# An eight-layer hybrid model: the first attention's loads split in halves over four groups, fewer raised semaphores, one weighing moved

## The edit

The load of every batch is in two halves of four pairs. For each next batch they are issued in quarters, one after the sends of each of the four groups of the current batch, each half with a semaphore of its own that counts through all batches; a half waits only for the four pairs whose place it takes. The stores of batches 2 and 3 now stand behind a quarter load. Only eight named semaphores are raised by 8 instead of 45. In the last shared batch `take` of the last expert stands before the second product of VectorE instead of after it.

```diff
+LOOPED = ("dve", "proj", "silu", "hidden", "down", "copied", "turned", "padded")
...
-                    if f == 1 and j > FRONT:
+                    if j > FRONT and f == (0 if kind == "shared" else 1):
                         take(j - 1)
...
+            def load_half(b, half, run):
+                lo = half * A_PAIRS // 2
+                load_parts(sp, loaded[half], b, run, qs, ks, parts_q, parts_k, lo, lo + A_PAIRS // 2)
...
             for g in range(GROUPS):
                 send_maxima(g)
+                nb, step = g // GPB + 1, g % GPB
+                if nb < B:
+                    if step == 0:
+
+                        sp.wait_ge(cut_stored[nb % 2].sem, cut_stored[nb % 2].at(PER_STORE * (nb // 2 + 1)))
+                    if step % 2 == 0 and nb >= 2:
+
+                        free = (nb - 2) * A_PAIRS + (step // 2 + 1) * A_PAIRS // 2
+                        sp.wait_ge(crossed.sem, crossed.at(6 * free))
+                    for run in ((0,), (1, 2))[step % 2]:
+                        load_half(nb, step // 2, run)
                 if g in (2, 3):
                     send_parts(g)
-                nb, step = g // GPB + 1, g % GPB
-                if nb < B and step < 2:
-                    if step == 0:
-
-                        sp.wait_ge(cut_stored[nb % 2].sem, cut_stored[nb % 2].at(PER_STORE * (nb // 2 + 1)))
-                    if step == 0 and nb >= 2:
-
-                        sp.wait_ge(crossed.sem, crossed.at(6 * A_PAIRS * (nb - 1)))
-                    for run in ((0, 1), (2,))[step]:
-                        load_parts(sp, loaded[nb % 2], nb, run, qs, ks, parts_q, parts_k)
...
-                    if p == 0:
-                        pe.wait_ge(ahead_half.sem, ahead_half.at(PER_LOAD))
-                    elif p == A_PAIRS // 2:
-                        pe.wait_ge(loaded[0].sem, loaded[0].at(PER_LOAD))
-                    elif p % A_PAIRS == 0:
-                        pe.wait_ge(loaded[batch(p) % 2].sem, loaded[batch(p) % 2].at(PER_LOAD * (batch(p) // 2 + 1)))
+                    half, first = divmod(p % A_PAIRS, A_PAIRS // 2)
+                    if first == 0:
+                        pe.wait_ge(loaded[half].sem, loaded[half].at(PER_LOAD * (batch(p) + 1)))
...
-        S = {name: Signal(nc, ctx, "s_" + name) for name in SIGNALS}
+        S = {name: Signal(nc, ctx, "s_" + name, LEAD if name in LOOPED else 0) for name in SIGNALS}
```

More of the change, by code:

```diff
@@ L2097, in decay_heads @@
                            "weighed", "a_weighed2", "a_valued", "a_normed", "a_oturned", "a_onormed"))
-        loaded, ahead_half = (S["loaded0"], S["loaded1"]), S["big"]
+        loaded = S["loaded0"], S["loaded1"]
         logs, tables, kept = S["chosen"], S["counted"], S["parted"]
@@ L2148, in _ @@
             sp.wait_ge(cut_stored[0].sem, cut_stored[0].at(PER_STORE))
-            for done, lo in ((ahead_half, 0), (loaded[0], A_PAIRS // 2)):
+            for half in range(2):
                 for run in range(len(RUNS)):
-                    load_parts(sp, done, 0, run, qs, ks, parts_q, parts_k, lo, lo + A_PAIRS // 2)
+                    load_half(0, half, run)
             for g in range(GROUPS):
                 send_maxima(g)
+                nb, step = g // GPB + 1, g % GPB
[7 more added lines that the diff above has]
+                        load_half(nb, step // 2, run)
                 if g in (2, 3):
                     send_parts(g)
-                nb, step = g // GPB + 1, g % GPB
-                if nb < B and step < 2:
-                    if step == 0:
-                        sp.wait_ge(cut_stored[nb % 2].sem, cut_stored[nb % 2].at(PER_STORE * (nb // 2 + 1)))
-                    if step == 0 and nb >= 2:
-                        sp.wait_ge(crossed.sem, crossed.at(6 * A_PAIRS * (nb - 1)))
-                    for run in ((0, 1), (2,))[step]:
-                        load_parts(sp, loaded[nb % 2], nb, run, qs, ks, parts_q, parts_k)
         @block.tensor
@@ L2501, in decay_heads @@
     for half in loaded:
-        half.passed(PER_LOAD * (B // 2))
-    ahead_half.passed(PER_LOAD)
+        half.passed(PER_LOAD * B)
     for s, n in ((expd0, 4), (scored, 3 * PAIRS), (maxed, 3 * PAIRS), (cut_ready, GROUPS), (turned, GROUPS), (rows_copied, GROUPS),
```

## The program it belongs to

```python
# layer 1: 16 heads of width 8
scores = einsum('bhqd,bhkd->bhqk', q, k) / sqrt(8)
scores = scores + causal - log1p(softplus(decay)[h] * log1p(distance))
y = softmax(scores) @ v;  x = x + y @ w_proj
# layers 2 and 4: 7 routed experts (top 2, limited capacity) and one shared
ye  = (silu(xe @ W1) * (xe @ W3)) @ W2          # per expert, on its slots
out = routed sum of gate * ye + (silu(h @ W1s) * (h @ W3s)) @ W2s
x = x + out
# layer 3: recurrent mixing; 5: attention; 6, 8: experts; 7: retention
```

## Where the time went without the edit

| what | value |
|---|---|
| median of 3 runs | 1615.46 us (1608.69 to 1619.09) |
| profiled execution | 1614.28 us, span 1612.4 us |
| mean granted TensorE clock | 0.914 |
| TensorE matmul busy | 1392.6 us (86%) |
| VectorE busy | 1000.7 us (62%) |
| ScalarE busy | 639.8 us (40%) |
| GpSimd busy | 404.0 us (25%) |

### Its profile

How to read it: one execution, slowest core, us unless ns; L and a number is a source line. 1 busy time by engine, 2 the same in 40 slices (tenths; PEclk the granted TensorE clock), 3 DMA queues, 4 the chain that set the end, 5 groups by cost and what they waited for, 6 DMA issues and landing times. The chain is left out here.

```text
span 1612.4 us, 21764 instructions
## 1 busy us (share of the span) xinstructions
PE 1392.6 (86%) x7738; PEld 781.1 (48%) x7738; DVE 1000.7 (62%) x1942; ACT 639.8 (40%) x1366; POOL 404.0 (25%) x424
## 2 busy tenths in 40 slices
PE   4598899889589868975999999998999888879998
PEld 2132233566334346652566666677344355653443
DVE  5587796733568956335899899954344565543444
ACT  3554455522134333221677777642422203224221
POOL 2243343336200014531443434401300001113000
PEclk9598999799799979996999999997999987959999
DMA  3221100601332151122111111102000010020000
GB/s 103 67 58 26 40 3 2 235 17 39 98 113 64 59 206 38 34 68 77 29 27 28 29 33 28 27 8 69 1 1 0 28 47 1 1 69 0 7 7 13
DMA packets 43272, 72.48 MB, mean 45 GB/s; under 512 B 10911, under 2 KB 23808, under 8 KB 41816
## 3 DMA queue, kind: packets, MB, share of 16 engines
q1 hardware_dynamic: 40484, 65.96, 13.4%
q0 software_dynamic: 2688, 5.21, 1.1%
HBM read 48.57 MB, written 14.29 MB: 39 GB/s over the span
## 5 line engine op out<-in xcount | busy, mean ns | idle before, releaser
L1889 ACT ACTIVATE prob<-sc,nmax 128x512 f32<-128x512 f32 (+3 forms) x256 | 131.5, 525 | 13.6 <-DVE nmax L1938 13.1
L2342 ACT ACTIVATE pt<-st 128x512 f32<-128x512 f32 (+1 forms) x192 | 90.2, 522 | 98.9 <-PE st L2253 59.4
L1950 DVE TENSOR_SCALAR prob<-prob,inv 128x512 f32<-128x512 f32 (+3 forms) x256 | 126.9, 548 | 3.4
L465 DVE TENSOR_TENSOR su<-sg,pu 128x512 f32<-128x512 f32 x78 | 53.7, 688 | 115.4 <-ACT sg L404 115.4
L1938 DVE TENSOR_REDUCE nmax<-sc 128x2 f32<-128x1024 f32 (+3 forms) x128 | 102.5, 821 | 33.5 <-PE sc L1840 32.6
L1899 ACT ACTIVATE probT<-tp 128x1024 f32<-128x1024 f32 (+1 forms) x96 | 84.7, 882 | 85.5 <-PE tp L1850 85.5
L340 PE MATMUL po<-hid,Wd 128*128 128x512 f32 x208 | 110.7, 614 | 7.6 <-DVE hid L469 7.6
L329 PE MATMUL pa<-xnT,Wg 128*128 (+1 forms) x208 | 110.5, 614 | 4.8 <-ACT su L392 4.1
L404 ACT ACTIVATE sg<-pa 128x512 f32<-128x512 f32 x78 | 46.6, 597 | 164.2 <-PE pg L333 164.2
L330 PE MATMUL pu<-xnT,Wu 128*128 (+1 forms) x208 | 109.2, 607 | 0.0
L1836 PE MATMUL sc<-kT,qT 64*128 64x128 f32 (+3 forms) x512 | 96.6, 475 | 4.5 <-POOL qT L1919 4.5
(11 more groups left out here) (347 smaller groups left out, 2818.5 us busy)
## 6 DMA issues: line engine op xcount, KB each, us to landing
vb<-v_rows SPq DMA_DIRECT2D x32, 256.0 KB, 5.2
shifted<-plain SPq DMA_DIRECT2D x128, 64.0 KB
outbox<-zeros SPq DMA_DIRECT2D x8, 512.0 KB, 6.4
back<-outbox SPq DMA_DIRECT2D x8, 512.0 KB, 5.9
Wg<-in_ff_wg SPq DMA_DIRECT2D x2, 1792.0 KB
Wu<-in_ff_wu SPq DMA_DIRECT2D x2, 1792.0 KB
Wd<-in_ff_wd SPq DMA_DIRECT2D x2, 1792.0 KB
rows_in<-xn SPq DMA_DIRECT2D x8, 256.0 KB, 5.3
```

Source lines behind the costliest of these rows:

```text
L1889: ins = nc.scalar.activation(prob[:, s % 3, e, at:at + w], sc[:, s % 2, e, at:at + w], ACT.Exp, bias=nmax[:, s % 3, e, i:i + 1], accum_out ...
L1950: ins = nc.vector.tensor_scalar(p, p, inv[:, s % 3, e, i:i + 1], None, ALU.mult)
L2342: nc.scalar.activation(pt[:, p % 2, e, u * T:u * T + w], st[:, n % 3, 0:w], ACT.Exp).then_inc(expd.sem, 1)
```

## A guess before measuring

The prediction took TensorE to bound the first attention, VectorE close behind, with late loads disturbing it. Terms of 17 us (loads), 5 us (weighing) and 2 us (opening) summed to 24 us, so 1591 us, between 1582 and 1604 us.

## On the chip

Change in run time: -1.6%.

The kernel takes 1588.8 us (median; 1588.43 to 1590.15) where it took 1615.2 us with the runs beside it: 26.4 us less, a ratio of 0.9842 with a 95% interval of 0.9809 to 0.9875, which is 20 to 31 us. The forecast was 1591 us. The profiled execution's span went from 1612.4 to 1587.2 us, 25.2 us less.

A forecast was written before the change was run, and what follows sets the result against it.

The forecast's parts named there:

- two waits of 6.8 and 6.5 us: First attention, loads of batches 2 and 3: TensorE's waits for row maxima should go, saving 9.4 + 8.6 = 18.0 us.
- the clock's dip: First attention's two disturbed stretches, at granted clocks 0.76 and 0.83: expected to go with the waits, within the 18.0 us.
- the loads' part: First attention: spreading each batch's load over four groups, a quarter in each, was to save net about 17 us.
- batch 1's wait of 2.2 us: First attention: a wait at batch 1, of which 2 us was counted as gain.
- new short waits: First attention: 3 us charged, for sends with about 1.6 us of slack and batch 1's halves ahead of stores.
- the strongest rival: First attention: a quarter load ahead of each of twelve sends costs about 2 us, 24 us, ending near 1620 us; no own chance.
- The net of 17 us: First attention: 18.0 us and 2 us of gains, against 3 us of charge, gave about 17 us.
- The weighing: End of each capacity layer: last expert's outputs weighed 3.0 us earlier, counted as 2.6 us a layer, 5.2 us for two.
- The opening: Kernel start: VectorE and ScalarE stand until 8.30 us for TensorE's queue raising fifteen semaphores; three left should save 2 us.
- The step that named the next bound: Kernel start: with fewer semaphores raised, the input should set the start, estimated at 6.2 us.

## Looking back

### Why the prediction was right

**The main cause: the small sends of row maxima no longer stand behind five sixths of a batch's load.** The forecast said 18.0 us from two waits of 6.8 and 6.5 us in the first attention. The loads alone, without the rest of the change, made the kernel 17.8 us faster (1596.12 against 1613.92 us), and in the changed kernel the two groups of pairs that had taken 21.10 and 20.30 us take 11.70 us each. The interval of the first of these two measurements is wide, 10 to 22 us less, but the trace of the loads alone says the same: layer 2 begins 18.0 us sooner.

The mechanism is an amount of bytes against a rate. Five sixths of a batch are 1.31 MB (four DMAs of 192 KB, four of 128 KB, at 1024 bytes a KB). From 116 us on the traffic ran at 105, 102, 67, 80 and 42 GB/s in stretches of 4 us, and it fell to 6 GB/s at 136 us: 1.58 MB, the whole batch, in 20 us, 79 GB/s. TensorE's wait for maxima sent from 123.49 us on ended at 136.09 us, with the load. TensorE ran out of other work at 129.3 us, 13.1 us after the load's first DMA (116.17 us), and at 79 GB/s some 1.04 MB drain in that, an estimate from these rows. The old 1.31 MB is over it; half a batch, 0.79 MB, and the change's quarter, 0.39 MB, are under it. The run that only moved the cut of the two-part load, from five repeats of a row and one to three and three, made the kernel 19.7 us faster (1594.20 against 1613.92 us), with the waits of over 6 us gone.

The estimate tells on which side of the line a cut lies, not how long the wait is. At 79 GB/s the 1.31 MB would be through 16.6 us after the first DMA and the wait would be 3.4 us, half of the 6.77 us measured. The two long waits ended 19.9 and 19.65 us after their load's first DMA, when the last sixth of the batch, issued behind the sends (127.62 us), had been moved as well, and in the last 4 us the DMA share was 0.11, under two of 16 engines. How much of that tail the order in the queue makes is open.

**What was not the main cause.** The half loads with semaphores of their own: the run with the cut at three and three had neither, and its layer 2 began 16.7 us sooner. Nor the few engines that a repeated load runs on. With one DMA for each repeat 8.2 engines were busy instead of 2.7 at 8 to 12 us after the load's start, yet the load and the wait behind it took 18.25 instead of 19.92 us. The waits fell from 6.8 and 6.5 only to 5.1 and 4.8 us, a new wait of 1.9 us came ahead of them, and the time was the same (1611.19 against 1611.06 us). With more packets in flight each took longer, 0.76 instead of 0.50 us on average for the 192 packets of 8 KB of this load; what holds the total at 80 to 90 GB/s is open. Whether another DMA queue for the sends would let them pass was not tried.

**The clock.** The forecast added the clock's dip to the waits, and that was right: a wait of 6.77 us cost its group 9.4 us. TensorE stood idle from 129.3 to 136.1 us, its granted clock was 0.50 of full speed, 1.2 of 2.4 GHz, in 132 to 142 us, and the other 2.6 us are work at that level: in this group TensorE was busy 14.31 us, for the same work that takes 11.63 us at full clock. With the waits gone the group runs at 1.00.

**Two terms of the loads' part were mis-sized, and nearly cancelled.** The forecast took back 2 us for batch 1's wait of 2.2 us. It is still there, with 2.24 us at 62.22 us: it is for the sends of the very first group, ahead of which no later load stands, and its place in time would have shown that. Before the change it began at 61.8 us, and batch 1's load was first issued at 62.98 us. And the forecast charged 3 us for new short waits, as each quarter load now stands ahead of a send, and batch 1's quarters ahead of the stores of batches 2 and 3. None came: all waits of TensorE for sends sum to 2.8 us after, of which 2.24 us are that first one, and the rest comes behind the last load. So the strongest rival too, 2 us of new wait in each of twelve groups, is refuted. The net of 17 us lies 1 us from the 18.0 us of the trace because the two errors pull against each other, which is luck.

**The weighing.** Forecast 2.6 us a layer, 5.2 us: the weighing of the last expert's outputs moved ahead of a product of VectorE, 3.0 us sooner. Alone it made the kernel 5.5 us faster (ratio 0.9967, interval 0.9949 to 0.9985). The reason was right: the chain of indirect stores, loads back and closing sums moved up until, in layer 2, the shared batch's sum bound it. There the gain was a little larger, 3.2 us in the traces, because a later load back had also been waited for before (0.40 us) and is not now. In layer 4 a wait of 0.78 us for the load back is left, and the gain was 2.6 us.

**The opening.** Forecast 2 us; VectorE first reads x at 5.82 us instead of 8.30 us, 2.5 us sooner, and 1.8 us of it are left at the first send of maxima. The wait was read rightly, for TensorE's queue and its raising of semaphores, but their number was not: TensorE raised 47, not fifteen, and three now. The step that named the next bound failed too: it is not the input, estimated at 6.2 us. VectorE's wait at 5.82 us ends with the release of the block, just behind GpSimd's last fill, which ends at 5.47 us. That the gain came out near the forecast is luck in so far. This part was not run alone; its size rests on the two traces. What the other two runs leave of the total (26.4 - 17.8 - 5.5 = 3.1 us) agrees, but the intervals of these runs are wider than that.

### What to carry to other kernels

When small urgent transfers share a queue with bulk loads, compare the bulk issued ahead of one of them with what drains until it is needed: the measured rate times the gap, a rough estimate that here told the right side but half the wait. If it is too much, cut the bulk more evenly among the gaps first; here that one line was worth all but some 1.3 us of the finer split. Price a wait of the matmul engine by the length of the disturbed period, not by the wait, as the clock can add to it (9.4 us for 6.8 us), and before taking back a wait look whether what you move lies ahead of it in time at all.

### What the runs showed of the hardware

More DMA engines busy did not make the load faster in proportion. In 4 to 16 us after its start the load of before moved at 102, 67 and 80 GB/s at shares of 0.47, 0.17 and 0.37, and the one with a DMA for each repeat at 92, 90 and 83 GB/s at 0.65, 0.51 and 0.57, for the same rows of 8 KB into 48 partitions of each half. A DMA share far below 1.0 thus does not say that a load has room to go faster.

Raising semaphores is not free. In the trace of the kernel before the 47 raises of TensorE's queue stand 0.15 us apart, from 0.82 to 7.86 us, and the opening was released at 8.25 us. ScalarE's 47 took 0.07 us and VectorE's 0.09 us each. With three raises on TensorE's queue the release came at 5.78 us, just behind GpSimd's last fill; fills and DMA issues were the same in both.
